# Packed input loads, a second clip on ScalarE, and row scalars on GpSimd in a four-batch block kernel

### What does this kernel compute?

```python
x = x + mamba(ctx_1024, layernorm(x), ...)        # conv over 4 taps, selective scan, 16 states
x = x + ffn0(layernorm(x), w_gate, w_up, w_down)  # 8-bit rows, ternary weights
x = x + softmax_attention(layernorm(x), ctx_1024, Wq, bq, Wk, bk)
x = x + ffn1(layernorm(x), w_fc, w_proj)

def act_quant(x):                       # ffn0, before each of its products
    scale = 128 / clip(max(abs(x), -1), 1e-5)
    return clip(round(x * scale), -128, 127) / scale
# ffn0: gate = q(x) Wg, up = q(x) Wu; h = fwht(silu(gate) * up); out = q(h) Wd   (Wd ternary)
# mamba: state = state * exp(dt * A) + dt * u * B ; y = sum over states of state * C
```

### What was edited?

- Head: eight small inputs become one packed load, the identity and the query/key weights another; contexts and x come as batch 0 and batches 1 to 3; the tap weights are loaded from ScalarE's queue in two halves. Batch 0's softplus is done in two halves, and its first two G products are made by VectorE.
- Second clip: VectorE's `quant2` (subtract, min, cast to bf16) goes. The rounded f32 values are transposed, and ScalarE copies them out with a Relu that gives 127 − q after clipping. The down weights are negated, and one matmul with a row of −127 column sums puts the offset back.
- Row scalars: variance plus epsilon, the factors GA, KK, DSC and WR go from VectorE to GpSimd, the negated means are no longer made, and the second absmax is one reduction over two banks.
- All five order lists are new.

```diff
 PE_ORDER = """
-sm_qk 0, sm_qk 1, sm_energy 0, sm_energy 1, conv 0, sm_turn 0, xdbl 0, sm_qk 2, sm_turn 1, dt_rows 0,
+conv 0, sm_qk 0, xdbl 0, dt_rows 0, sm_qk 1, sm_energy 0, sm_energy 1, conv 1, xdbl 1, sm_turn 0, sm_qk 2,
...
 SP_ORDER = """
-load_ctx 0, load_qk, load_ctx 1, load_conv, load_ctx 2, load_x 1, load_weight 1, load_small, load_eye,
-load_x 0, load_weight 2, store_bc 0, load_weight 0, load_b 0 0, load_c 0 0, load_b 0 1, load_ctx 3,
+load_pack, load_ctx0, load_dtw, load_x0, load_ctx, load_weight 0, load_weight 4, store_bc 0, load_x,
+load_b 0 0, load_weight 3, load_c 0 0, load_b 0 1, load_b 0 2, load_weight 1, load_c 0 1, load_weight 2,
...
+            for i in range(2):
+                act.dma_start(CW[:, 2 * i:2 * i + 2, :], convw[2 * i:2 * i + 2, :].partition_broadcast(P))\
+                    .then_inc(d_cw[i], 16)
+            act.dma_start(EYEQK[:, :, :], eyeqk).then_inc(d_eyeqk, 16)
...
+            def drive(b, s):
+                g, c = STEPS * b + s, s % T
+                dve.wait_ge(s_dtu, 2 * b + c + 1)
+                dve.wait_ge(d_b[0], 16)
+                dve.tensor_tensor(G[:, g % NG, :, :], BS[:, 0, :, :],
+                                  DTU[:, b % 2, c, :].unsqueeze(1).to_broadcast([P, NQ, L]),
+                                  ALU.mult).then_inc(s_gv, 1)
...
-            def quant2(p, k):
-                t = PARTS[p][1][k]
-                n = TILES[p] + k
-                dve.wait_ge(s_yq, 2 * n + 2)
-                dve.wait_ge(s_hB, 2 * n + 2)
-                dve.tensor_scalar(Q2[:, t, :], YQ[:, t, :], ROUND, QB - 1, ALU.subtract, ALU.min)\
-                    .then_inc(s_q2, 1)
...
+                for c in range(4):
+                    mm = pe.transpose(bank_a(p, i)[:, c * P:(c + 1) * P],
+                                      YQ[:, t, (4 * i + c) * P:(4 * i + c + 1) * P], EYE[:, :])
+                mm.then_inc(s_q2T, 1)
...
+                act.activation(Q2T[:, t, 4 * i:4 * i + 4, :].rearrange("p c l -> p (c l)"), bank_a(p, i), ACT.Relu,
+                               bias=QTOP[:, 0:1], scale=-1.0).then_inc(s_q2t, 1)
...
+                pe.matmul(bank_a(p, k)[:, 0:D], ONES[0:1, :], DCOL[:, :], start=True, stop=False)
...
-                dve.tensor_scalar(VE[:, i, ts[0]:ts[-1] + 1], MV[:, i, ts[0]:ts[-1] + 1, 1], scale, add,
-                                  ALU.mult, ALU.add).then_inc(done, 2 * k)
...
+                pool.tensor_scalar(VE[:, i, rows], MV[:, i, rows, 1], scale, add, ALU.mult, ALU.add)\
+                    .then_inc(biased, 1)
+                pool.wait_ge(biased, p + 1)
                 pool.tensor_tensor(RS[:, i, rows], VE[:, i, rows], MHALF[:, rows], ALU.pow).then_inc(after, 1)
...
+                pool.tensor_scalar(DSC[:, t:t + 1], AMT[:, t:t + 1], WSC[:, 2:3], 1.0, ALU.mult, ALU.mult)\
+                    .then_inc(s_dsc, 1)
```

More of the change, by code:

```diff
@@ L55 @@
[L55 to L59, removed]
@@ new lines @@
+ysum 1 1, ysum 1 2, turn_x 0 2, turn_x 0 3, hadamard 0 2, hadamard 0 3, ysum 1 3, ysum 1 4, ysum 1 5,
+turn_q2 0 0, turn_q2 0 1, turn_q2 0 2, turn_q2 0 3, down 0 0, down 0 1, ysum 1 6, turn_x2 0, ysum 1 7,
+attend 0, turn_y 1, turn_x3 0, fc 0 0, skip 2, fc 0 1, turn_q1 1, fc 0 2, gate_up 1 0, fc 0 3, ysum 2 0,
+turn_h 0 0, gate_up 1 1, turn_h 0 1, turn_h 0 2, gate_up 1 2, turn_h 0 3, gate_up 1 3, project 0 0, turn_x 1 0,
+turn_x 1 1, ysum 2 1, hadamard 1 0, hadamard 1 1, project 0 1, turn_x 1 2, ysum 2 2, turn_x 1 3, conv 3,
@@ new lines @@
+hadamard 1 2, hadamard 1 3, xdbl 3, ysum 2 3, dt_rows 3, ysum 2 4, turn_q2 1 0, turn_q2 1 1, ysum 2 5,
+turn_q2 1 2, turn_q2 1 3, ysum 2 6, ysum 2 7, down 1 0, down 1 1, turn_y 2, skip 3, turn_x2 1, attend 1,
+turn_q1 2, gate_up 2 0, turn_x3 1, gate_up 2 1, gate_up 2 2, fc 1 0, gate_up 2 3, turn_x 2 0, turn_x 2 1,
+fc 1 1, hadamard 2 0, fc 1 2, hadamard 2 1, ysum 3 0, ysum 3 1, fc 1 3, turn_x 2 2, turn_x 2 3, turn_h 1 0,
+hadamard 2 2, turn_h 1 1, hadamard 2 3, turn_h 1 2, ysum 3 2, turn_h 1 3, turn_q2 2 0, turn_q2 2 1,
@@ new lines @@
+project 1 0, turn_q2 2 2, turn_q2 2 3, ysum 3 3, down 2 0, down 2 1, project 1 1, ysum 3 4, turn_x2 2,
+ysum 3 5, attend 2, ysum 3 6, turn_x3 2, ysum 3 7, fc 2 0, turn_y 3, turn_y 4, fc 2 1, turn_q1 3, fc 2 2,
+gate_up 3 0, fc 2 3, gate_up 3 1, turn_q1 4, turn_h 2 0, gate_up 4 0, gate_up 4 1, turn_h 2 1, turn_h 2 2,
+turn_x 3 0, turn_x 3 1, turn_h 2 3, hadamard 3 0, hadamard 3 1, project 2 0, turn_x 4 0, turn_x 4 1,
+turn_q2 3 0, hadamard 4 0, hadamard 4 1, turn_q2 3 1, project 2 1, turn_q2 4 0, turn_q2 4 1, down 3 0,
@@ L92 @@
+quant_y 4 1, copy_q2 4 0, copy_q2 4 1, copy_x2 3, copy_x2 4, copy_x3 3, copy_x3 4, gelu 3 0, gelu 3 1,
+gelu 4 0, gelu 4 1, copy_h 3 0, copy_h 3 1, copy_h 4 0, copy_h 4 1
 """
 DVE_ORDER = """
-sm_max 0, w_conv, sm_max 1, sm_norm 0, sm_norm 1, z_stats 0, z_stats 1, sm_max 2, lost 0, diag_d, a_neg,
-eye_bf16, sm_norm 2, softplus 0, dt_u 0, scan 0 0, read_out 0 0, scan 0 1, read_out 0 1, scan 0 2,
-read_out 0 2, scan 0 3, read_out 0 3, scan 0 4, read_out 0 4, weight_scales 0, weight_scales 1, sm_max 3,
@@ L97 @@
[L97 to L106, removed]
@@ L117 @@
-range3 3 0, range3 4 0, hidden_stats 3 0, hidden_stats 3 1, hidden_mean 3 0, hidden_stats 4 0,
-hidden_stats 4 1, hidden_mean 4 0, range4 3 0, rows_out 3 0, range4 4 0, rows_out 4 0
+w_conv, sm_max 0, sm_max 1, a_neg, lost 0, z_stats 0, diag_d, z_stats 1, sm_norm 0, softplus 0, dt_u 0,
+sm_norm 1, drive 0 0, drive 0 1, scan 0 0, read_out 0 0, scan 0 1, read_out 0 1, sm_max 2, scan 0 2,
+read_out 0 2, scan 0 3, read_out 0 3, sm_norm 2, scan 0 4, scan 0 5, read_out 0 4, lost 1, weight_scales 0,
+z_stats 2, read_out 0 5, scan 0 6, weight_scales 1, sm_max 3, read_out 0 6, scan 0 7, softplus 1, dt_u 1,
@@ new lines @@
+read_out 0 7, sm_norm 3, scan 1 0, read_out 1 0, weight_center 0, gate_y 0, scan 1 1, read_out 1 1,
+weight_center 2, rows_x1 0, weight_center 1, quant1 0, fix_q1 0, times_up 0 0, times_up 0 1, times_up 0 2,
+scan 1 2, times_up 0 3, read_out 1 2, scan 1 3, read_out 1 3, scales2 0 0, scan 1 4, read_out 1 4, scan 1 5,
+read_out 1 5, scales2 0 1, scan 1 6, read_out 1 6, lost 2, scan 1 7, read_out 1 7, softplus 2, rows_x2 0,
+dt_u 2, gate_y 1, rows_x3 0, rows_x1 1, range3 0 0, quant1 1, range3 0 1, scan 2 0, fix_q1 1, read_out 2 0,
@@ new lines @@
+hidden_stats 0 0, hidden_stats 0 1, hidden_mean 0 0, scan 2 1, read_out 2 1, times_up 1 0, hidden_stats 0 2,
+times_up 1 1, z_stats 3, times_up 1 2, range4 0 0, hidden_stats 0 3, hidden_mean 0 1, times_up 1 3,
+rows_out 0 0, scan 2 2, scan 2 3, read_out 2 2, read_out 2 3, scales2 1 0, range4 0 1, rows_out 0 1, scan 2 4,
+read_out 2 4, scan 2 5, read_out 2 5, scan 2 6, scales2 1 1, read_out 2 6, scan 2 7, read_out 2 7, lost 3,
+gate_y 2, softplus 3, dt_u 3, rows_x2 1, rows_x1 2, quant1 2, fix_q1 2, rows_x3 1, times_up 2 0, times_up 2 1,
@@ new lines @@
+times_up 2 2, range3 1 0, range3 1 1, times_up 2 3, scan 3 0, read_out 3 0, scan 3 1, read_out 3 1,
+hidden_stats 1 0, hidden_stats 1 1, hidden_mean 1 0, scales2 2 0, scan 3 2, read_out 3 2, scan 3 3,
+hidden_stats 1 2, hidden_stats 1 3, read_out 3 3, scales2 2 1, hidden_mean 1 1, range4 1 0, scan 3 4,
+range4 1 1, read_out 3 4, rows_out 1 0, scan 3 5, read_out 3 5, scan 3 6, rows_x2 2, read_out 3 6,
+rows_out 1 1, scan 3 7, read_out 3 7, rows_x3 2, gate_y 3, gate_y 4, range3 2 0, range3 2 1, rows_x1 3,
@@ new lines @@
+load_b 0 0, load_weight 3, load_c 0 0, load_b 0 1, load_b 0 2, load_weight 1, load_c 0 1, load_weight 2,
+store_bc 1, load_b 0 3, load_c 0 3, load_c 0 2, load_c 1 0, load_b 1 1, load_b 1 0, load_b 1 2, store_bc 2,
+load_had, load_c 1 2, load_c 1 1, load_b 1 3, load_c 1 3, load_b 2 1, load_c 2 0, load_b 2 0, load_b 2 3,
+load_c 2 2, load_b 2 2, load_c 2 1, load_c 2 3, store_bc 3, store 0 0, load_b 3 0, load_b 3 1, store 0 1,
+load_c 3 1, load_c 3 0, load_b 3 2, load_c 3 3, load_c 3 2, load_b 3 3, store 1 1, store 1 0, store 2 0,
@@ L144 @@
+store 3 0, store 2 1, store 4 1
 """
@@ L196, in build @@
         NROUND = sb("NROUND", [P, 1])
+        C127 = sb("C127", [P, 1], BF16)
+        DCOL = sb("DCOL", [1, D])
+        QTOP = sb("QTOP", [P, 1])
         WSUM = sb("WSUM", [P, 5])
@@ L289, in bank_a, with banks_a @@
         def bank_a(p, i):
-            return FREE[i] if p == LAST1 else R[i][:, :]
+            return FREE[i] if p == LAST1 else R[i]
+        def banks_a(p):
+            if p == LAST1:
+                return HP[:, 0, :, :].rearrange("p n l -> p (n l)")
+            return RR[:, :, :].rearrange("p i l -> p (i l)")
         def bank_m(p, i):
@@ L297, in bank_m @@
             return R[2][:, :]
-        d_ctx = [sem(f"d_ctx{b}") for b in range(B)]
-        d_x = [sem(f"d_x{b}") for b in range(B)]
-        d_in, d_cw, d_xp, d_dtw, d_vec, d_alog = (sem(n) for n in (
-            "d_in", "d_cw", "d_xp", "d_dtw", "d_vec", "d_alog"))
-        d_qk, d_eye, d_had = (sem(n) for n in ("d_qk", "d_eye", "d_had"))
+        d_ctx0, d_ctx = sem("d_ctx0"), sem("d_ctx")
```

(182 more changed lines are left out.)

399 lines of the change are left out of this document (187 added, 212 removed).

### What does the profiler show before the change?

The page is one execution under the profiler, slowest core; times in us unless marked ns, Lnnn a source line. Parts: engine busy times, 40 slices in busy tenths (PEclk is TensorE's granted clock), DMA queues, the critical chain, the costliest instruction groups (busy, mean ns, idle before and its releaser), DMA issues.

```text
span 317.9 us, 3861 instructions
## 1 busy us (share of the span) xinstructions
PE 245.2 (77%) x1048; PEld 166.8 (52%) x1052; DVE 256.0 (81%) x473; ACT 203.3 (64%) x376; POOL 194.2 (61%) x157
## 2 busy tenths in 40 slices
PE   3886555886569767669789785777988978899896
PEld 3654443563157644337367563433766733587565
DVE  0545999987889888987579999898899968887755
ACT  2699999999486766739158856547852444426170
POOL 0036998895999477995099817949993340220331
PEclk9999776899795999897999979899999999999999
DMA  5949742710102314140003050430200000000001
GB/s 137 339 165 362 284 170 57 231 66 1 66 3 70 132 66 132 37 163 0 0 1 144 24 186 14 136 133 0 69 0 1 33 2 0 0 3 16 0 3 49
DMA packets 9734, 26.21 MB, mean 82 GB/s; under 512 B 2024, under 2 KB 4208, under 8 KB 9072
## 3 DMA queue, kind: packets, MB, share of 16 engines
q1 hardware_dynamic: 9712, 25.96, 23.8%
HBM read 24.78 MB, written 1.18 MB: 82 GB/s over the span
## 4 chain that ended last, share of the span: by engine, by line
PE 35%; DVE 23%; issue 15%; POOL 14%; ACT 7%; DMA 4%; SPq 1%; DVEq 0%; POOLq 0%; ACTq 0%
PE R L700 6%; PE R L607 6%; DVE HP L1000 6%; POOL G L1287 5%; POOL PR L1297 4%; PE Y L480 3%; DVE Z L1010 3%; DMA BS<-bc 3%; PE R L674 3%; PE R L444 2%; PE R L583 2%; DVE XM L1088 2%; PE R L688 2%; ACT SG L818 1%; PE R L597 1%
## 5 line engine op out<-in xcount | busy, mean ns | idle before, releaser
L1287 POOL TENSOR_TENSOR G<-BS,DTU 128x1024 f32<-128x1024 f32 x32 | 75.2, 2369 | 8.9 <-DVE DTU L933 8.9
L1000 DVE TENSOR_TENSOR_SCAN HP<-HP,G 128x1024 f32<-128x1024 f32 x32 | 72.8, 2287 | 3.4 <-ACT HP L772 3.4
L772 ACT ACTIVATE HP<-DT,ANEG 128x255 f32<-128x255 f32 x128 | 53.1, 464 | 0.1
L1297 POOL TENSOR_TENSOR PR<-Z 128x512 f32<-128x512 f32 x32 | 40.8, 1285 | 5.9 <-PE Y L480 3.8
L480 PE MATMUL Y<-PR,EYE 128*128 128x256 f32 x128 | 38.8, 446 | 7.0 <-POOL PR L1297 7.0
L1010 DVE TENSOR_TENSOR Z<-CS,HP 128x1024 f32<-128x1024 f32 x32 | 38.6, 1214 | 0.9 <-POOL PR L1297 0.4
L480 PEld LDWEIGHTS Y<-PR,EYE 128*128 128x128 f32 x128 | 27.5, 224 | 16.7 <-POOL PR L1297 11.7
L674 PE MATMUL R<-WFC,X3T 128*128 128x512 f32 x52 | 27.8, 661 | 10.3 <-ACT HG L866 7.4
L1266 POOL TENSOR_TENSOR RS<-VE,MHALF 128x2 f32<-128x2 f32 (+1 forms) x15 | 10.1, 674 | 40.4 <-DVE VE L1034 36.2
L700 PE MATMUL R<-WPR,HT 128*128 128x256 f32 x112 | 27.4, 401 | 1.3 <-ACT HT L876 0.7
L607 PE MATMUL R<-HAD,XTS 128*128 128x256 f32 x112 | 27.3, 399 | 0.5 <-ACT XTS L825 0.5
(11 more groups left out here) (217 smaller groups left out, 537.7 us busy)
## 6 DMA issues: line engine op xcount, KB each, us to landing
BS<-bc SPq DMA_DIRECT2D x16, 512.0 KB, 4.8
CS<-bc SPq DMA_DIRECT2D x16, 512.0 KB, 4.5
X<-in_x SPq DMA_DIRECT2D x4, 256.0 KB, 5.9
HA<-in_wup SPq DMA_DIRECT2D x1, 1024.0 KB, 8.2
HG<-in_wdown SPq DMA_DIRECT2D x1, 1024.0 KB, 7.8
XM<-in_wgate SPq DMA_DIRECT2D x1, 1024.0 KB, 4.8
WFC<-in_wfc SPq DMA_DIRECT2D x1, 1024.0 KB, 9.8
WPR<-in_wproj SPq DMA_DIRECT2D x1, 1024.0 KB, 7.3
```

The costliest lines, as they stand in the source:

```text
L772: i = act.activation(HP[:, g % 2, n, 1:L], DT[:, b % 2, c, 1:L], ACT.Exp, scale=ANEG[:, c, NQ * q + n:NQ * q + n + 1])
L1000: dve.tensor_tensor_scan(hh, hh, G[:, g % NG, :, :].rearrange("p n l -> p (n l)"), 0.0, ALU.mult, ALU.add).then_inc(s_scan, 1)
L1287: pool.tensor_tensor(G[:, g % NG, :, :], BS[:, n % NBC, :, :], DTU[:, b % 2, c, :].unsqueeze(1).to_broadcast([P, NQ, L]), ALU.mult).then_i ...
L1297: pool.tensor_tensor(PR[:, g % 2, :, :], Z[:, g % NZ, 0:2, :], Z[:, g % NZ, 2:4, :], ALU.add).then_inc(s_pair, 1)
```

### What were the times without the change?

| what | value |
|---|---|
| median of 3 runs | 318.43 us (318.18 to 322.07) |
| the profiled execution's time, its span | 319.74 us, 317.9 us |
| VectorE (DVE) busy | 256.0 us (81%), 473 instructions |
| TensorE (PE) busy | 245.2 us (77%) |
| ScalarE (ACT) busy | 203.3 us (64%) |
| GpSimd (POOL) busy | 194.2 us (61%), 157 instructions |
| chain that ended last, shares | PE 35%, DVE 23%, issue 15%, POOL 14%, ACT 7%, DMA 4% |

### What did the forecast say?

The prediction took VectorE to pace the scan's stage, GpSimd close behind, and a latency chain to bound the head. Gains of 6 + 11 + 1 = 18 us gave 300 us, with 288 to 311 as the range.

### Did it help?

Slower: a run takes 6.8% more time than it did.

The changed kernel is slower: 340.94 us median (339.02 to 342.95, 4 runs) against 318.31 us before, a ratio of 1.068 with an interval of 1.058 to 1.079. The profiled execution took 341.63 us, its span 339.7 us.

What follows compares the result with a forecast made beforehand.

Steps and rivals of the forecast that it cites:

- the 67 scalars: On VectorE: about 67 other row scalars at some 0.2 us go, 13.6 us, counted within the 23 us of relief.
- My strongest rival: Scalars on GpSimd queue behind products over 2 us, VectorE waits, head's gain is lost: about 317 us; within 2% had 0.10.
- The sum of 18 us: Whole kernel: 6 us from the head, 11 from VectorE and 1 from the tail, giving 300 us.
- The head was to win 6 us: Head: convolution first, starting near 6 us instead of 12.19; store and first scan follow about 6 us earlier.
- VectorE was to lose 23 us of its time: VectorE: clip 9.0, variances 4.4 and other scalars 13.6 us go, two G products add about 4: 23 of 256 us less.
- Half of VectorE's time was to be won: GpSimd has little room where it feeds the scan, so half of VectorE's 23 us counts as won: 11 us.
- The tail was to win 1 us: Tail: the clip's link between ScalarE passes goes, but transposes turn f32 and down products gain a matmul: 1 us gained.

### Why was the prediction wrong?

**The main cause: GpSimd takes 2.4 to 3.3 times as long to subtract a per-row value as to add one.** The change stops making negated means and lets GpSimd subtract the mean in the two centring steps. That is the step of my prediction that failed: I treated it as the removal of small VectorE operations, counted among the 67 scalars, and gave the centring itself no price at all. It is what made the kernel slow. The 128x1024 step went from 1.17 to 3.71 us and the 128x256 step from 0.48 to 1.16 us, 25.7 us over 16 instructions. With the negated means made and added again, and all else of the change kept, the kernel took 317.9 us instead of 340.9: 23 us from this one step. The subtraction put alone into the kernel before, with nothing but the sign and the operation changed, took 329.5 us against 318.8. It is not the operand's place (a packed tile gave 3.71 us as well) nor the order of the two operations (multiplying first gave 3.71 us).

It costs 23 us in the changed kernel and 11 us in the old one because of where it stands. Half of the 16 steps, some 13 us of the extra time, run between batch 0's last scan and the last scan of all, the other half after it. With the subtraction the first stretch takes 10.9 to 13.7 us longer in the changed kernel (194.4 us against 183.5 and 180.7 in two executions of this code with the means added), but only 3.2 us longer in the old one (192.6 against 189.4). There GpSimd was busy for 75% of the stretch before anything was added, in the changed kernel with the means added for 83%; that it had less time to spare is my reading, not a separate test. After the last scan the loss is 9.3 us and 6.1 us. In the changed kernel's chain HD (1024 columns) and D (256 columns) hold 7% and 2% of the span, and the last two HD steps follow each other at its end with no product beside them. The chain of waits of the changed kernel at its end (start, length, what):

```profile
325.71 3.69 POOL HD L1444
329.42 1.23 DVE GM L1263
331.32 3.72 POOL HD L1444
335.06 1.23 DVE GM L1263
336.88 0.48 DVE XO L1279
```

The kernel before ended with TensorE's last projection and the same XO, its last HD steps hidden behind the products.

My strongest rival was that the scalars on GpSimd queue behind its products, VectorE's relief turns into waiting and the head's gain is lost (317 us). Its time is what the kernel takes once the subtraction is gone, but its way is only partly seen: the head's gain was mostly lost, while VectorE's relief did shorten the middle, and what the scalars on GpSimd cost by themselves was not tried. Neither I nor the rival had the loss itself.

**The sum of 18 us (6 for the head, 11 for VectorE, 1 for the tail) failed as well.** The starts of the scans cut the time into stretches (us, from one profiled execution each; the last column is the changed kernel with the negated means made and added again):

| stretch | before | changed | means added |
|---|---|---|---|
| start to first scan | 31.1 | 31.9 | 29.7 |
| first scan to batch 0's last scan | 30.3 | 32.2 | 33.7 |
| batch 0's last to batch 3's last scan | 189.4 | 194.4 | 180.7 |
| last scan to the end | 67.1 | 81.3 | 72.0 |

- *The head was to win 6 us, since what lies between would stay.* The first scan came 1.4 us earlier with the means added and 0.8 us later in the changed kernel. This difference is not the subtraction's: in five kernels with this head, with the subtraction or without, the first scan starts between 28.2 and 31.9 us, and batch 0's last between 61.5 and 64.1, never ahead of the old kernel's 61.4. The convolution did start near 6 us, at 6.72. But its 16 products took 6.47 us instead of 3.68. TensorE had been idle until then, while before it had worked on queries and keys since 4.89 us, and these had been the slow ones (kernel before, timeline):

```profile
4.89 3.78 PE L490 MATMUL R<-CT,WQK 128*128 128x256 f32 x8 [4.89 <-DMA BQK<-in_bk]
...
12.19 3.68 PE L444 MATMUL R<-CT,WCONV 128*128 128x256 f32 x16
```

  Eight products took 3.78 us there, and 16 of the same shape 3.68 us later on. So putting the convolution first gave it the slow start that queries and keys had had. The granted clock is 1.00, the level of 2.4 GHz, in all these stretches, so that row does not explain it. The rest was lost behind the convolution. From the store of B and C to the first scan 16.2 us pass instead of 12.0. In the changed kernel's timeline the softplus correction (RES) stands behind the softmax's row maximum in VectorE's list:

```profile
18.84 0.41 POOL L1362 TENSOR_SCALAR WB<-EB 128x256 f32<-128x256 f32 x1 [0.32 <-ACT EB L783]
...
20.88 0.69 DVE L1023 TENSOR_REDUCE NMX<-RR 128x2 f32<-128x512 f32 x1 [1.45 <-PE RR L525]
...
21.56 0.76 DVE L981 SCALAR_TENSOR_TENSOR RES<-WB,EB 128x256 f32<-128x256 f32 x2
```

  Its input is ready at 19.25 us and it starts at 21.56, 2.3 us later. The other 2 us are VectorE's two G products, which take 4.50 us in the changed kernel; in two of the five kernels, where GpSimd's own product started later against them, they took 2.35 us, and only 14.3 us passed from the store to the first scan.
- *VectorE was to lose 23 us of its time.* VectorE's busy time fell by 11 us. The lengths of its instructions, added up, fell by 18 (277.8 to 259.4 us). Most of the rest of the 23 went to eight normalisations of the softmax, which stayed and are busy for 6.5 us instead of 2.6. And of the 18 us some 7 had never been busy time: I priced each scalar at its mean of 0.2 us, but scalars that follow each other overlap. In the kernel before, WR, a row factor, starts at 281.01 us for 0.21 us and the next instruction already at 281.13. The clip's mean of 1.14 us was no steady price either: its median is 0.70 us and its longest 2.57 us.
- *Half of VectorE's time was to be won.* Between batch 0's end and the last scan the kernel with the means added gains 8.7 us, most of the 11. Part of that goes with the granted clock: the kernel with another order of Gelu and Silu, whose code is the same up to the last scan, gains 5.9 us (183.5 against 189.4). Between 76 and 100 us, where its granted clock was 0.65 instead of 1.00, it fell 4.6 us behind, and made 1.8 us of that good later. VectorE does pace most of this stretch, even more than I took: operations of 8.3 us in sum, given back to it without any dependence, lengthened it by 8.9 to 10.7 us from batch 1's third scan on. So half was too low and 23 was too high, and 8.7 us against my 11 came out near by luck.
- *The tail was to win 1 us.* It lost 4.8 us (67.1 to 72.0). TensorE is busy there for 61.9 us instead of 58.2 in windows from the last scan on. The one-row products that put the clip's offset back stand on the chain. Four first-layer products at 254.5 us take 3.7 us, and the next four 2.0: from 254.5 to 257.9 us the granted clock is 0.50, the level of 1.2 GHz. In the kernel that gave VectorE the clip's time back, the clock stayed at 1.00 after the last scan, and the tail took 70.5 us. The chain of the kernel with the means added:

```profile
254.47 3.69 PE PB L717 x4
...
289.67 0.62 PE RR L666 x2
290.29 0.98 PE RR L668 x8
291.27 0.62 PE HP L666 x2
291.89 0.99 PE HP L668 x8
```

  Removing two table loads in that stretch by another order of Gelu and Silu did not give time back; it made the stretch 2.0 us longer. So of the 4.8 us about 1.5 (72.0 − 70.5) go with the clock; how the other 3.4 split between the f32 transposes, the offset and the new orders was not tried.

With the means added, head and batch 0 (−2.0), the middle (+8.7) and the tail (−4.8) leave 1.9 us in the profiled execution, and over all runs a ratio of 0.9995. Differences of a few us go with TensorE's granted clock: of this kernel's ten executions the slowest, 321.5 us, had the lowest, 0.92, and the five at 0.951 and 0.957 took 317.1 to 318.0 us. The 23 us are not of that kind: the old kernel with the subtraction had 0.915 to 0.939, the old one without it 0.91 to 0.951, and even its fastest execution was 6 us above the slowest without.

### What carries over to other kernels?

Price each line of a diff whose operation code changes, even when shape, engine and count stay: an addition on GpSimd is no measure for a subtraction there, and one row with the new code is worth more than a sum over the old ones. Negating the value once and adding it was the remedy here. Price work that is taken off an engine by that engine's busy time, not by counts times means, since short instructions overlap and a mean can hide waits. Work moved earlier gains only if what it used to run beside does not come to stand in front of its successors.

### What did the runs show of the hardware?

- GpSimd's tensor-scalar operation with a per-row scalar at 128x1024 in f32: 1.12 us with an addition, 3.71 us with a subtraction; at 128x256, 0.48 and 1.15 us. From the two sizes, an estimate: 0.8 ns for each further column with the addition, 3.3 ns with the subtraction. Its tensor-tensor operation shows no such gap: sum and difference of two 128x512 tiles took 1.27 us each. "GPSIMD Engine Reference" of the Trainium skill, section 4.1, calls operations with one input roughly line-rate there; the additions here bear that out, the subtractions do not, and the measurement decides.
- VectorE and GpSimd hold each other up. VectorE's normalisation of 128x256 tiles has a median of 0.35 us, but one of them took 2.5 us while GpSimd made two G products (the kernel with the means added, timeline, with the two instructions of a group in one row):

```profile
43.04 4.64 POOL L1386 TENSOR_TENSOR G<-BS,DTU 128x1024 f32<-128x1024 f32 x2
...
45.31 2.80 DVE L1034 TENSOR_SCALAR HT<-HT,RINV 128x256 f32<-128x256 f32 x2
```

  The pair of normalisations ends at 48.11, shortly after the products do at 47.68. The removed clip shows the like (0.68 to 2.57 us), and so does the operation that was put in its place (0.68 to 2.45 us). It goes both ways. In the head of the changed kernel GpSimd's G product starts during the first of VectorE's two and takes 3.11 us instead of 2.4; VectorE's second one starts behind it and takes 3.37 us instead of 1.22, and the two together 4.50. With the means added, GpSimd's starts only during VectorE's second: it takes 3.00 us, and VectorE's two together 2.35. The Trainium skill's "GPSIMD Engine Reference", section 1, names contention on the SBUF interfaces that the two engines share, for VectorE's modes with two ports and its operations with two inputs in SBUF. The trace agrees that the two slow each other; it does not show in which mode VectorE ran.
